# Attention on one core: three heads of a tile's output projection issued ahead of the values of the same step, the fourth head in the next step

### Which function is being tuned?

```python
HEADS, KV_GROUPS, SWA_SIZE = 16, 4, 128          # D = 16, QG = 4
x = x + 0.5 * ffn(layernorm(x))
h = layernorm(x)
Q = (h @ Wq).reshape(B, T, KV_GROUPS, QG, D)
K = (h @ Wk).reshape(B, T, KV_GROUPS, D)
V = (h @ Wv).reshape(B, T, KV_GROUPS, D)
scores = einsum('btgqd,bsgd->bgqts', Q, K) / sqrt(D)
allowed = (j <= i) & (i - j < SWA_SIZE)
p = softmax(where(allowed, scores, -1e30))
att = einsum('bgqts,bsgd->btgqd', p, V).reshape(B, T, M)
x = x + att @ Wo + bo                            # the projection
x = x + 0.5 * ffn(layernorm(x))
```

### What does the change do?

For the projections of tiles 0 to 3, heads 0 to 2 are issued in the step with u % 4 == 3 between the turn and the values, and head 3 in the next step (u % 4 == 0) between the scores and the turn. The projections of the later tiles stay where they were. The products and their order within one projection are the same.

```diff
-            def project(i, at=bank[5]):
-                pe.wait_ge(s_ol, i + 1)
-                if at is bank[5] and not (isinstance(i, int) and i == TT - 2):
-                    pe.wait_ge(s_rden, i + 2)
-                left = [[v[:, h * P:(h + 1) * P] for h in range(QG)] for v in head_parts(i)]
-                right = [[w[:, C_WO + h * H:C_WO + (h + 1) * H] for h in range(QG)] for w in (ah, al)]
-                product(at[:, 0:H], left, right).then_inc(s_wo, 1)
+            def project(i, at=bank[5], heads=range(QG)):
+
+                if heads[0] == 0:
+                    pe.wait_ge(s_ol, i + 1)
+                    if at is bank[5] and i != TT - 2:
+                        pe.wait_ge(s_rden, i + 2)
+                high, low = head_parts(i)
+                for h in heads:
+                    for row, w in ((high, ah), (high, al), (low, ah)):
+                        m = pe.matmul(at[:, 0:H], row[:, h * P:(h + 1) * P], w[:, C_WO + h * H:C_WO + (h + 1) * H],
+                                      start=h == 0 and row is high and w is ah, stop=h == QG - 1 and row is low)
+                if heads[-1] == QG - 1:
+                    m.then_inc(s_wo, 1)

             def step(u):
                 t = u // 4 - 1
                 scores(u // 8, u % 8, u < 8)
+                if u % 4 == 0 and 2 <= t < TT - 2:
+                    project(t - 2, heads=range(QG - 1, QG))
                 if u == UNITS - 3:
                     pe.wait_ge(s_xl, 2 * PAIRS + 1)
                 if u >= 2:
                     turn(u - 2, u % 2, u < 4)
                 if u % 4 == 2 and t >= 0:
                     turn_sums(t)
+                if u % 4 == 3 and 1 <= t < TT - 3:
+                    project(t - 1, heads=range(QG - 1))
                 if u >= 3:
                     unit_values(u - 3)
-                if u % 4 == (3 if t < TT - 3 else 2) and t >= 1:
+                if u % 4 == 2 and t >= TT - 3:
                     project(t - 1)
```

### What does the profiler show before the change?

How to read it: one execution, slowest core, us unless ns; L and a number is a source line. 1 busy time by engine, 2 the same in 40 slices (tenths; PEclk the granted TensorE clock), 3 DMA queues, 4 the chain that set the end, 5 groups by cost and what they waited for, 6 DMA issues and landing times.

```text
span 335.4 us, 6969 instructions
## 1 busy us (share of the span) xinstructions
PE 297.0 (89%) x1882; PEld 247.7 (74%) x1888; DVE 265.8 (79%) x736; ACT 204.9 (61%) x626; POOL 175.8 (52%) x251
## 2 busy tenths in 40 slices
PE   8998999999999899998999997589999999999800
PEld 3676978999974488676877876467789789899700
DVE  3988997976667985998789899989879778566636
ACT  2565854577650467898899886683557356566500
POOL 7237732777671057764665554443277226666710
PEclk9998999999999999999999999999999999999965
DMA  6969657343225103443332233900024623433246
GB/s 208 285 156 284 217 154 222 100 129 99 86 73 189 73 18 79 102 97 86 87 82 55 65 79 98 261 2 2 17 107 141 183 84 82 127 85 100 73 159 230
DMA packets 50741, 40.06 MB, mean 119 GB/s; under 512 B 14091, under 2 KB 45583, under 8 KB 50576
## 3 DMA queue, kind: packets, MB, share of 16 engines
q1 hardware_dynamic: 46960, 31.16, 34.0%
q0 software_dynamic: 3744, 8.47, 7.0%
HBM read 21.54 MB, written 13.60 MB: 105 GB/s over the span
## 4 chain that ended last, share of the span: by engine, by line
PE 21%; POOL 18%; DVE 17%; issue 14%; ACT 12%; DMA 11%; SPq 6%; POOLq 0%; DVEq 0%; ACTq 0%
PE psum L988 12%; POOL y_dram L585 11%; ACT prob L889 5%; POOL yi L579 4%; SPq L468 4%; POOL xg_dram L567 3%; DMA y_dram<-y,yi 3%; DVE x L1583 3%; DMA yab<-y_dram 2%; ACT pall L910 2%; PE psum L1100 2%; DMA x<-x_in 2%; SPq L459 1%; DMA xg<-xg_dram 1%; DMA qring<-qs 1%
## 5 line engine op out<-in xcount | busy, mean ns | idle before, releaser
L585 POOL DMA_INDIRECT y_dram<-y,yi x46 | 49.5, 1076 | 35.3 <-POOL yi L579 16.8
L650 POOL TENSOR_SCALAR_AFFINE_SELECT pcur<-pall 128x512 fp32r<-128x512 f32 x64 | 41.3, 649 | 38.3 <-ACT pall L910 27.5
L889 ACT ACTIVATE prob<-psum,nmax 128x128 f32<-128x128 f32 x128 | 45.5, 379 | 8.6 <-DVE nmax L1697 8.3
L567 POOL DMA_INDIRECT xg_dram<-xa,idx x32 | 33.6, 1049 | 30.6 <-DVE idx L1482 21.4
L1093 PE MATMUL psum<-dnw,uh 128*128 x184 | 38.8, 303 | 0.7 <-DVE uh L1577 0.7
L1100 PE MATMUL psum<-zeros 128*128 128x512 bf16 x142 | 35.4, 400 | 1.9 <-POOL zeros L521 1.5
L988 PE MATMUL psum<-guh,th 128*128 x92 | 33.7, 366 | 0.6 <-DVE tl L1560 0.6
L744 ACT ACTIVATE sg<-psum 128x176 f32<-128x176 f32 x46 | 14.6, 318 | 26.1 <-PE psum L988 26.1
L988 PE MATMUL psum<-guh,tl 128*128 x92 | 29.8, 324 | 0.0
L988 PE MATMUL psum<-gul,th 128*128 x92 | 29.6, 322 | 0.0
L1093 PEld LDWEIGHTS psum<-dnw,uh 128*128 128x128 f32 x184 | 28.1, 189 | 1.7 <-issue 1.5
(11 more groups left out here) (259 smaller groups left out, 911.0 us busy)
## 6 DMA issues: line engine op xcount, KB each, us to landing
xg<-xg_dram SPq DMA_DIRECT2D x46, 130.0 KB, 2.3
graw<-w_blocks SPq DMA_DIRECT2D x22, 256.0 KB, 4.9
yab<-y_dram SPq DMA_DIRECT2D x8, 512.0 KB, 5.4
qring<-qs SPq DMA_DIRECT2D x64, 64.0 KB, 2.1
xg_dram<-padrow SPq DMA_DIRECT2D x17, 130.0 KB, 3.1
wsm<-w_small SPq DMA_DIRECT2D x1, 1216.0 KB, 6.1
sraw<-w_blocks SPq DMA_DIRECT2D x3, 384.0 KB, 6.6
out_dram<-x SPq DMA_DIRECT2D x4, 256.0 KB, 2.2
```

The source lines that it names most:

```text
L567: pool.indirect_dma_start(xg_dram, bass.IndirectOffsetOnAxis(ap=idx[:, a, t:t + 1].bitcast(U32), axis=0), xa[:, t, :], None, bounds_check= ...
L585: pool.indirect_dma_start(y_dram, bass.IndirectOffsetOnAxis(ap=yi[:, s:s + 1].bitcast(U32), axis=0), y[:, s % YR, :], None, bounds_check=T ...
L650: pool.affine_select(out=pcur[:, s, w, :].rearrange("p (h q) -> p h q", h=QG), in_=pall[:, s, w, :].rearrange("p (h q) -> p h q", h=QG), c ...
L889: i = act.activation(prob[:, s, h * P:(h + 1) * P], bank[2 * s + h // 2][:, lo:lo + P], ACT.Exp, bias=nmax[:, s, h:h + 1], accum_out=psums ...
```

### How fast was the old version?

| | before |
|---|---|
| median of 3 runs | 336.82 us (336.57 to 338.64) |
| the profiled execution: own time / span | 337.1 us / 335.4 us |
| granted TensorE clock, mean | 0.973 |
| TensorE matmul busy | 297.0 us, 89% of the span |
| VectorE busy | 265.8 us, 79% |
| ScalarE busy | 204.9 us, 61% |
| GpSimd busy | 175.8 us, 52% |
| busy in the 9.00 us from 178.00 (attention): PE / DVE / ACT / POOL | 8.28 / 7.38 / 8.08 / 5.69 us |

### What did the forecast say?

In the attention, TensorE, VectorE and ScalarE were taken as nearly full, handing over once a tile. Gains of 3 x 0.7 + 0.2 = 2.3 us from 336.8 gave 334.5 us; predicted 334.6 us, between 333.6 and 336.3.

### Did it help?

New time over old: 0.9898, so faster.

The changed kernel took 334.83 us as the median of 6 runs (332.01 to 337.01); the kernel before took 337.73 us in 6 runs beside them (336.01 to 339.72). The ratio is 0.9898, with a 95% interval of 0.9854 to 0.9943. Single executions of either kernel spread over some 4 to 8 us, and the long ones are those with a low mean granted TensorE clock (332.01 us at 0.978, 336.54 us at 0.963, both of the changed kernel). So the profiled executions' own times are no measure of the change: this one took 337.01 us.

What follows compares the result with a forecast made beforehand.

Steps and rivals of the forecast that it cites:

- That the products go into the wait for att: Attention, TensorE: nine products (1.07 us) fill the 0.72 us idle; values 0.25 us later, scores 1.2 and turn 0.8 us earlier.
- That ScalarE, not VectorE, sets the gain in three of the tiles: Attention: VectorE gains 1.1 to 1.2 us of its wait, but ScalarE can gain no more than its 0.76 us.
- The size of ScalarE's share, 0.7 us a tile: Attention: 0.7 us gained per tile for three of four moved projections, taken from ScalarE's 0.76 us wait for the turn.
- the claim that ScalarE's chain has no other large gap: Attention, ScalarE: from its wait for the turn to the next rden, its chain has no other large gap; no size given.
- 0.2 us behind the fourth moved projection: Attention, fourth moved projection: VectorE fills the wait with statistics and has only 0.18 us left, counted as 0.2 us.
- The sum, 2.3 us, and the time, 334.6 us: Whole kernel: 3 x 0.7 + 0.2 = 2.3 us off 336.8 us gives 334.5 us; 334.6 us was predicted.
- That the later stages pass it on: Stages behind the attention: they follow it in one chain, so they were expected to pass on the 2.3 us.
- The feared delay of the values and of the turn by the fourth head: Attention, slower case: later values and turn become limits, 0.25 + 0.36 us in each of four tiles, about 338.5 us.

Runs made afterwards that it cites:

- the zeros added further on: Changed kernel plus twelve products of zeros in TensorE's idle stretches of steps 28 to 30: median 334.11 us in 6 runs, ratio 0.9899 to the kernel before.

### Why was the prediction right, and where it was short?

The main cause of the measured outcome: nine of the projection's twelve products now start where TensorE idled 0.72 us for att. They take 1.14 us, so they fill that wait and push the values back by 0.32 us. The next turn (transpose) of the probabilities then stands 0.81 us earlier after the att write (2.90 instead of 3.71 us), and ScalarE, whose only other printed wait in each of three tiles is some 0.37 us behind the att write in both kernels, starts the tile's further exponentials 0.90 us earlier. The tile periods, from one att write to the next, shrink from 10.5 to 9.57 us in three tiles and from 13.27 to 12.98 us in the fourth, 3.07 us in all. With heads 0 to 2 put back behind the values and the fourth head left in the next step, the three tiles went back to 10.40 us and the kernel was level with the one before (ratio 1.0011, interval 0.9975 to 1.0047).

- **That the products go into the wait for att.** Right. The values were forecast to start 0.25 us later and start 0.32 us later after the att write; the scores 1.2 us earlier and are 1.17 us earlier, and so is VectorE's row maximum, forecast at 1.1 to 1.2 us; the turn 0.8 us earlier and is 0.81 us earlier.
- **That ScalarE, not VectorE, sets the gain in three of the tiles.** Right. Moving the fourth head alone brought the scores 0.35 us forward and left the turn, and was worth 0.08 to 0.11 us a tile. Putting all four heads ahead of the values kept the turn where the changed kernel has it, delayed the scores 0.35 us, and cost 0.09 to 0.10 us a tile.
- **The size of ScalarE's share, 0.7 us a tile.** This is the step that was short: it measured 0.91 to 0.94 us. The printed wait for the turn (0.76 us, and 0.74 us in the tile shown here) was taken as the most that could be gained, and rounded down; the claim that ScalarE's chain has no other large gap left out a small one. ScalarE of the kernel before, then the row maximum of VectorE that the exponentials at 188.30 wait for:

```profile
185.99 0.37 ACT L889 ACTIVATE prob<-psum,nmax 128x128 f32<-128x128 f32 x1
186.24 0.21 ACT L889 ACTIVATION_READ_ACCUMULATOR prob<-psum,nmax 128x1 f32 x1
187.20 0.60 ACT L910 ACTIVATE pall<-psum 128x512 fp32r<-128x512 f32 x1 [0.74 <-PE psum L1231]
187.69 0.62 ACT L931 ACTIVATE oh<-att 128x512 fp32r<-128x512 f32 x1
188.30 0.37 ACT L889 ACTIVATE prob<-psum,nmax 128x128 f32<-128x128 f32 x1
```

```profile
187.49 0.69 DVE L1697 TENSOR_REDUCE nmax<-psum 128x4 f32<-128x512 f32 x1
```

  From the start of the last exponential to that of the copy of the turned probabilities ScalarE took 187.20 - 185.99 = 1.21 us before and 174.12 - 173.73 = 0.39 us after, 0.82 us less. That is more than the printed 0.74 us, because ScalarE's instructions overlap as they are shown. Where nothing is awaited, the copy starts 0.09 us after the start of the readout before it (176.50 against 176.41 in the changed kernel), and that readout is shown 0.22 us long. Counting idle time from the shown end of the readout leaves this overlap out. Then there was a second wait, too short to be printed: from the copy of att to the next exponentials took 188.30 - 187.69 = 0.61 us before and 175.13 - 174.61 = 0.52 us after, since the row maximum before ended at 188.18 us, just ahead of 188.30. The earlier scores removed these 0.09 us. 0.82 + 0.09 = 0.91 us. In the other two tiles the copy came 1.22 and 1.23 us after the last exponential before, which gives 0.92 and 0.93 us in the same way. The two parts also appear apart: 0.81 to 0.85 us a tile with all four heads early, where the copy of att to the next exponentials took 0.61 us again, and 0.08 to 0.11 us with only the fourth moved.
- **0.2 us behind the fourth moved projection,** where VectorE fills the wait with statistics. Right in its cause, and it was 0.29 us. There VectorE sets the gain: its row maximum starts 3.66 us after the att write instead of 3.93 us, 0.27 us earlier, of which only 0.18 us were printed as idle time. ScalarE's copy of the turn comes 0.84 us earlier and buys nothing more, since ScalarE then waits for VectorE:

```profile
193.39 0.69 DVE L1704 COPY_PREDICATED psum<-sel_q,psum 128x512 f32<-128x512 int32 x1
```

```profile
194.92 0.37 ACT L889 ACTIVATE prob<-psum,nmax 128x128 f32<-128x128 f32 x1 [0.55 <-DVE nmax L1707]
```

- **The sum, 2.3 us, and the time, 334.6 us.** Measured in the tiles: 3.07 us, three quarters of a microsecond more, nearly all of it from ScalarE's share. That the measured 334.83 us still lies 0.2 us from the forecast is partly luck: the kernel before took 337.73 us in six runs where the forecast started from the 336.8 us of three, and the medians lie 2.9 us apart and not 2.3, so two misses cancel.
- **That the later stages pass it on.** The runs bear it out. The medians lie 2.9 us apart in the first comparison (334.83 against 337.73) and 2.5 us in the second (335.39 against 337.85), and the second ratio of 0.9892 has an interval of 0.9847 to 0.9937, in which 3.07 us (a ratio of 0.991) lies. Executions with a mean clock of 0.977 or more took 331.5 to 332.5 us with the change and 334.9 to 336.7 us without, 3.1 us between the medians. In the kernel with all four heads early, whose clock did not fall behind 200 us in its profile, 2.74 of the 2.77 us saved in the tiles were still there at the att write of tile 7. A least-squares fit to all 73 times with their mean clocks, one level for each kernel and one slope for all, is an estimate of what the edits are worth at the same clock: 3.2 us for the change (within 0.5 us), 2.7 us for all four heads early (0.6) and 0.8 us for the fourth head alone (0.6), beside 3.07, 2.77 and 0.40 us in the tiles. It takes the clock as given, so it can't show whether a change moves the clock. One profile alone would have denied the gain: in the changed kernel's first profiled execution the stretch from att of tile 6 to att of tile 7 took 14.15 us instead of 11.02 us and gave the 3.07 us back.
- **The feared delay of the values and of the turn by the fourth head** did not bind. TensorE shows no wait in the first three of these tiles any more, and the values' 0.32 us cost nothing that the tile shows: with the values 0.35 us later still, in the kernel with all four heads early, the tile grew by 0.09 to 0.10 us, which ScalarE's later exponentials account for. The price of this case was also added up wrongly: 0.25 + 0.36 us in each of four tiles is 2.44 us, and so about 339.2 us and not 338.5.

The 3.1 us lost in that execution go with the granted clock: the same stretch took 11.02 and 11.04 us in the two of six profiles without a fall in it, and 12.45 to 14.42 us in the four with one. The rows of the first profile of the changed kernel:

```profile
206.00:216.00 10.00, 5.93 (x33) 4.40 (x32) 9.40 (x18) 7.54 (x32) 4.58 (x7) 1.00 0.84 221
216.00:221.00 5.00, 4.67 (x24) 4.57 (x25) 2.38 (x5) 2.75 (x11) 1.10 (x2) 0.66 0.00 0
221.00:226.00 5.00, 4.44 (x30) 3.40 (x28) 4.72 (x12) 3.84 (x15) 3.57 (x5) 1.00 0.00 0
226.00:231.00 5.00, 5.00 (x25) 4.37 (x25) 3.15 (x12) 0.83 (x2) 0.64 (x2) 0.66 0.01 3
```

The granted clock averages 0.66 in two stretches, that is 1.2 GHz for part of each, behind ten microseconds in which TensorE was busy 5.93 us. The kernel before was granted 1.00 from 196 to 231 us in its profile. But the change is not what decides it: the clock of the kernel with only the fourth head moved, whose attention takes nearly as long as before, fell in the same part of the program and that kernel took 14.42 us from att 6 to att 7. The clock of the kernel with all four heads early, whose tiles are nearly as short as the changed kernel's and whose TensorE was busy 6.07 us in the same ten, did not fall there, and it took 11.04 us. Two profiles of the changed kernel itself put 14.15 and 13.42 us between the same two instructions. Over all runs the mean clock was 0.970 in 29 of the kernel before and 0.968 in 18 of the changed kernel; whether the change lowers it a little was not settled. The Trainium skill (TensorE: Matmul & The Clock Gate, Part 1: The HAM clock gate) says of the products at the lower clock at a kernel's start that their number varies from run to run of one kernel. The traces here agree, for a stretch in the middle of a kernel: 14.15 against 13.42 us. What tips a given execution was not settled.

### What carries over to other kernels?

Look for a wait on an engine's queue that is followed, in its own order, by work that does not depend on what is awaited, and put that work in front; size the gain by the engine that waits behind it, from start to start of its instructions rather than by the printed idle time, because instructions overlap as they are shown, and a second wait of a tenth of a microsecond hides in an instruction that starts late. Of several engines fed by the moved work, look for the one whose chain closes the period: here, in three tiles, the turn for ScalarE was worth 0.8 us and the scores for VectorE 0.1 us, while in the fourth tile VectorE was that engine and the gain was 0.29 us. Where single executions spread more than the change is worth, read it from the period of the stage that was changed, and use many runs for the rest.

### What did the runs show of the hardware?

- The granted clock falls between 214 and 234 us in four of the six profiles taken, and between 22 and 30 us in five of the six (0.62 from 24 to 28 us in that of the kernel before), with nearly the same instructions (in the changed kernel's first profile it was 1.00 from 14 to 36 us); where it fell late, 1.4 to 3.4 us were lost between att of tile 6 and att of tile 7 (12.45 to 14.42 us against 11.02).
- The period of a tile, by contrast, repeats to 0.01 us: 9.57, 9.58, 9.57 in one profile of the changed kernel and 9.57, 9.57, 9.57 in another (9.58, 9.56, 9.56 with the zeros added further on). The stage's own rhythm is a far finer measure than the whole time, which spread from 331.54 to 339.48 us.
- Two products, both of 128x128 by 128x256, start 0.12 us apart in a run of them, while each is shown as 0.28 us long; the cost of moving one is the distance of the starts (in the kernel before twelve took 196.59 - 195.16 = 1.43 us).
- The printed idle time of ScalarE and VectorE is short of what they can gain by about the overlap of successive instructions: 0.74 us printed and 0.82 us gained on ScalarE, 0.18 us printed and 0.27 us gained on VectorE.
